# Flamingo block on one core: OT and W ahead of the second expert's down products in the second turn, the third expert's down product in the third turn

## What was changed

In the second turn (turn.second) the split of OT comes right behind the gate on VectorE, and W comes behind dn0 on TensorE, ahead of dn2; the rounding of OT comes ahead of the second expert's weights on ScalarE. The third expert's silu products gate_up(4) and gate_up(5) come between and behind the two residual adds. Its rounded activations come at the end of the turn on ScalarE; their split, the split of the last four chunks of W2 on VectorE, and the down product itself (dn4, now an item "late" in bank 7) come in the third turn, with the bias sum and the store of that row tile. On ScalarE the normalising of the next duo changes places with the rounding of the third expert's W1.

```diff
 PLAN
-    + [("O0", 0, "this"), ("O1", 2, "this"), ("xT0", 1, "next"), ("xT1", 3, "next"), ("vnorm", 4, "next")]
+    + [("O0", 0, "this"), ("O1", 2, "this"), ("xT0", 1, "next"), ("xT1", 3, "next"), ("vnorm", 4, "next"), ("late", 7, "third")]
...
 SP
+                if turn.third:
+                    sp.wait_ge(y_ready, 1)
+                    sp.dma_start(out_v[0], tile_rows[:, 0, :]).then_inc(y_stored, 16)
...
 POOL
-                if turn.second:
+                if turn.third:
                     pool.wait_ge(b2_loaded, 16)
-                if turn.prev:
+                    pool.wait_ge(w_lo, CHUNKS)
+                    pool.wait_ge(coefs_moved, 16 * pieces_before(1))
+                    bias_sum(0, turn_of(1))
+                    taken(pool, turn, "late")
+                    add_bias(0, turn_of(1))
+                    pool.wait_ge(y_ready, 1)
+                if turn.prev and not turn.second:
                     pool.wait_ge(coefs_moved, 16 * pieces_before(D))
                     bias_sum(0)
...
 ACT
+                def round_silu():
+                    for i in (4, 5):
+                        sca.wait_ge(acted, 2 * (D - 1) + i - 3)
+                        round_act(i, silu_u[:, i % 2])
...
+                if turn.next and turn.kind == "mid":
+                    normalise(D + 1)
                 if turn.second:
                     round_weights(W1 + 2 * KC, W2, 3)
-                if turn.next and turn.kind == "mid":
-                    normalise(D + 1)
...
                 if turn.second:
+                    round_output()
                     round_weights(W2 + KC, W2 + 2 * KC, 4)
...
-                if turn.this and turn.kind != "first":
+                if turn.this and turn.kind != "first" and not turn.second:
                     round_output()
-                if turn.prev:
-                    for i in (4, 5):
-                        sca.wait_ge(acted, 2 * (D - 1) + i - 3)
-                        round_act(i, silu_u[:, i % 2])
+                if turn.prev and not turn.second:
+                    round_silu()
...
+                if turn.second:
+                    round_silu()
...
 DVE
+                if turn.third:
+                    split_act(4, silu_u[:, 0], 1)
+                    split_act(5, silu_u[:, 1], 1)
                 if turn.prev and turn.kind != "tail":
                     split_act(0, act_t[:, 0])
                     split_act(1, act_t[:, 1])
                 if turn.second:
                     split_weights(W1 + 2 * KC, W2)
+                if turn.third:
+                    split_weights(W2 + 2 * KC, CHUNKS)
...
+                if turn.third:
+                    free = full(dve, turn, "late")
+                    taken(dve, turn_of(1), "dn2")
+                    v.scalar_tensor_tensor(tile_rows[:, 0, :], bank[BANK["late"]][:], tile_coefs[:, 0, 2 * NE - 1:2 * NE],
+                                           tile_rows[:, 0, :], ALU.mult, ALU.add).then_inc(free, 1)
...
                 if turn.second:
+                    split_output()
                     split_weights(W2 + KC, W2 + 2 * KC)
...
-                if turn.second:
-                    split_weights(W2 + 2 * KC, CHUNKS)
                 if turn.prev and turn.kind != "tail":
                     combine()
...
+                    add_attention(0)
+                    if turn.second:
+                        gate_up(4)
+                    add_attention(1)
+                if turn.second:
+                    down(0)
+                    down(2)
+                    gate_up(5)
...
 PE
+                def do_late():
+                    dst = item("late")
+                    pe.wait_ge(w_lo, CHUNKS)
+                    pe.wait_ge(act_ready, 8)
+                    done("late", down_chain(dst, NE - 1, 0))
...
                 if turn.next:
                     turn_x()
                     do_value_norm()
+                if turn.third:
+                    do_late()
...
                     do_down(0)
                     if turn.kind != "tail":
                         do_rank()
-                    for i in (1, 2):
-                        do_down(i)
-                    if turn.kind != "last":
-                        do_down(3)
+                    if not turn.second:
+                        do_down(1)
+                        do_down(2)
+                        if turn.kind != "last":
+                            do_down(3)
                 if turn.this:
...
-                if turn.prev:
+                if turn.second:
+                    do_down(2)
+                elif turn.prev:
```

More of the change, by code:

```diff
@@ L92, in in_turn @@
                 break
-            absent = item in ("dn1", "dn3", "dn5") and len(turn.tiles) < 2
-            n += b == bank and present(kind, turn.kind) and not absent
+            absent = item in ("dn1", "dn3", "dn5") and len(turn.tiles) < 2 or item == "dn4" and turn.second
+            n += b == bank and (turn.third if kind == "third" else present(kind, turn.kind)) and not absent
         return n
@@ L128, in __init__ @@
         def __init__(self, kind, D, second=False, general=False):
-            self.kind, self.D, self.second, self.general = kind, D, second, general
+            self.kind, self.D, self.second, self.third, self.general = kind, D, second, D == 2, general
             self.this, self.next, self.prev = (present(k, kind) for k in ("this", "next", "prev"))
@@ L534, in body @@
                 for k in turn.tiles:
+                    if turn.second:
+                        break
                     sp.wait_ge(y_ready, k + 1)
@@ L644, in finish, with add_bias @@
                     taken(pool, turn, f"dn{2 * (NE - 1) + u}")
+                    add_bias(u)
+                def add_bias(u, turn=turn):
                     row = tile_rows[:, turn.tiles[u] % ROW_TILES, :]
@@ L651, in add_rows, with bias_sum @@
                                     ALU.add).then_inc(rows_added, 1)
-                def bias_sum(u):
+                def bias_sum(u, turn=turn):
                     for e in range(NE):
@@ L697, in body @@
                     add_rows(0)
-                elif turn.prev:
+                elif turn.prev and not turn.second:
                     if len(turn.tiles) > 1:
@@ L1166, in next_keys, with gate_up, add_attention, split_act @@
                                     ALU.mult).then_inc(free, 1)
-                def split_act(i, src):
+                def gate_up(i):
+                    dve.wait_ge(silu_tanh, 2 * (D - 1) + i - 3)
+                    for m in range(2):
+                        k = 2 * (i - 4) + m
+                        ins = v.tensor_scalar(silu_u[:, i % 2, m, :], bank[BANK[f"up{i}"]][:, m * 2 * U:(m + 1) * 2 * U],
+                                              un_up[:, NE:NE + 1], b1_half[:, k:k + 1], ALU.mult, ALU.add)
+                    ins.then_inc(bank_free[BANK[f"up{i}"]], 1)
+                    taken(dve, turn, f"up{i}")
+                    v.scalar_tensor_tensor(silu_u[:, i % 2], act_t[:, i % 2], 1.0, silu_u[:, i % 2],
+                                           ALU.add, ALU.mult).then_inc(acted, 1)
+                def add_attention(u):
+                    free = full(dve, turn, f"W{u}")
+                    v.scalar_tensor_tensor(x1[:, u, :], bank[BANK[f"W{u}"]][0:U, :], un_on[0:U, 0:1], xr[:, u, :],
+                                           ALU.mult, ALU.add).then_inc(free, 1)
+                    taken(dve, turn, f"W{u}")
+                    norm_stats(u, x1, ln2_st, ln2_mv, ln2_stats, ln2_mean, 2 * D + u + 1)
+                def split_act(i, src, D=D):
                     e, half = divmod(i, 2)
@@ L1658, in do_down, with down_chain @@
                         pe.wait_ge(act_ready, 6 * (D - 1) + 2 * e + 2)
-                    done(f"dn{i}", split_chain(dst[:], [(lambda s, k=k: act[:, s, e, k, at:at + P],
-                                                              lambda s, k=k: w_split[:, W2 + e * KC + k, s, :])
-                                                             for k in range(KC)]))
+                    done(f"dn{i}", down_chain(dst, e, at))
+                def down_chain(dst, e, at):
+                    return split_chain(dst[:], [(lambda s, k=k: act[:, s, e, k, at:at + P],
+                                                 lambda s, k=k: w_split[:, W2 + e * KC + k, s, :]) for k in range(KC)])
+                def do_late():
[3 more added lines that the diff above has]
+                    done("late", down_chain(dst, NE - 1, 0))
                 def do_rank():
@@ L1818, in body @@
                     if turn.general:
-                        for name in ("xT0", "xT1", "gram_down", "up5"):
+                        for name in ("xT0", "xT1", "gram_down", "late"):
                             pe.wait_ge(bank_free[BANK[name]], turn.before(name))
```

## The computation

```python
x = x + tanh(g_xattn) * attention(layernorm(x), ctx, w_q, w_k, w_v, w_out, mask)   # 32 heads of 16, 8 KV groups
h = layernorm(x)
ratio = mean(|h[:, 16:]|) / (mean(|h[:, :16]|) + 1e-8)                # per batch row, spread over s
gate = softmax([h, ratio] @ gate_w + gate_b); two largest, renormalised, of each batch row's first position
out_e = act_e(h @ w1[e] + b1[e]) @ w2[e] + b2[e]                      # act: tanh, gelu, silu; all 512 wide
x = x + tanh(g_ffn) * (top_0 * out_j0 + top_1 * out_j1)
```

## Baseline

| | |
|---|---|
| time, median of 3 (lowest to highest) | 449.17 us (448.95 to 449.58) |
| profiled execution: time, span | 445.19 us, 443.5 us |
| PE busy | 411.8 us (93%), 3493 matmuls |
| DVE, ACT, POOL busy | 308.8 (70%), 232.9 (53%), 173.5 us (39%) |
| mean granted TensorE clock | 0.991 of full |
| chain that ended last | PE 71%, DVE 15%, ACT 5%, POOL 4% |

### Its profile

The page is one execution under the profiler, slowest core; times in us unless marked ns, Lnnn a source line. Parts: engine busy times, 40 slices in busy tenths (PEclk is TensorE's granted clock), DMA queues, the critical chain, the costliest instruction groups (busy, mean ns, idle before and its releaser), DMA issues.

```text
span 443.5 us, 9451 instructions
## 1 busy us (share of the span) xinstructions
PE 411.8 (93%) x3493; PEld 319.8 (72%) x3493; DVE 308.8 (70%) x830; ACT 232.9 (53%) x478; POOL 173.5 (39%) x264
## 2 busy tenths in 40 slices
PE   1887999968999999999999999999999999999995
PEld 1786799834889459975799559985888558855952
DVE  4668978796767559484785848487758569495774
ACT  3456658980686235940578324960696037713620
POOL 7424115005250466206850356406250575039170
PEclk9999999996999999999999999999999999999999
DMA  8779130100402012300231002300200012001101
GB/s 283 270 290 289 23 108 2 47 2 1 132 3 48 1 37 88 78 6 0 66 91 48 2 26 73 100 8 24 86 2 9 1 37 96 0 2 42 49 3 52
DMA packets 24252, 28.00 MB, mean 63 GB/s; under 512 B 14888, under 2 KB 15112, under 8 KB 23688
## 3 DMA queue, kind: packets, MB, share of 16 engines
q1 hardware_dynamic: 23768, 21.03, 17.2%
q10 hardware_dynamic: 432, 6.30, 3.7%
HBM read 19.40 MB, written 3.67 MB: 52 GB/s over the span
## 4 chain that ended last, share of the span: by engine, by line
PE 71%; DVE 15%; ACT 5%; POOL 4%; issue 2%; DMA 1%; SPq 0%; DVEq 0%; ACTq 0%; POOLq 0%
PE bank L1545 19%; PE bank L1547 19%; PE bank L1546 19%; PE bank L1556 3%; DVE w_slots L996 2%; PE bank L1524 2%; PE bank L1589 2%; DVE probs L1102 2%; PE bank L1575 2%; DVE top L1099 2%; POOL probs L670 1%; DVE sums L1111 1%; PE bank L1533 1%; PE bank L1595 1%; DMA x_sb<-x 1%
## 5 line engine op out<-in xcount | busy, mean ns | idle before, releaser
L656 POOL TENSOR_TENSOR w_slots<-b_sb,tile_coefs 128x512 f32<-128x512 f32 x39 | 41.1, 1055 | 150.9 <-DMA tile_coefs<-coefs 148.8
L1545 PE MATMUL bank<-hT,w_slots 128*128 128x224 f16 x384 | 99.4, 259 | 0.1
L1547 PE MATMUL bank<-hT,w_slots 128*128 128x224 f16 x384 | 99.4, 259 | 0.0
L1546 PE MATMUL bank<-hT,w_slots 128*128 128x224 f16 x384 | 99.4, 259 | 0.0
L1545 PE MATMUL bank<-w_slots,act 128*128 128x512 f16 x168 | 63.7, 379 | 1.6 <-DVE act L1174 1.6
L938 ACT ACTIVATE h<-x,ln_r 112x512 f32<-112x512 f32 x16 | 13.0, 813 | 97.9 <-POOL ln_r L694 97.9
L1547 PE MATMUL bank<-w_slots,act 128*128 128x512 f16 x168 | 63.7, 379 | 0.0
L1546 PE MATMUL bank<-w_slots,act 128*128 128x512 f16 x168 | 63.7, 379 | 0.0
L670 POOL TENSOR_TENSOR probs<-probs,sum_rec 112x512 f32<-112x512 f32 x31 | 32.0, 1064 | 49.8 <-DVE sum_rec L1113 49.8
L1135 DVE SCALAR_TENSOR_TENSOR tile_rows<-bank,tile_coefs,tile_rows 128x512 f32<-128x512 f32 x40 | 29.1, 748 | 19.4 <-PE bank L1547 13.9
L1545 PEld LDWEIGHTS bank<-hT,w_slots 128*128 128x128 f16 x384 | 38.7, 101 | 0.7 <-issue 0.3
(11 more groups left out here) (225 smaller groups left out, 950.0 us busy)
## 6 DMA issues: line engine op xcount, KB each, us to landing
w_slots<-w ACTq DMA_DIRECT2D x2, 3072.0 KB, 11.3
x_sb<-x SPq DMA_DIRECT2D x8, 448.0 KB, 3.7
xr<-x SPq DMA_DIRECT2D x8, 448.0 KB, 4.6
out<-tile_rows SPq DMA_DIRECT2D x14, 256.0 KB, 2.0
ctx_sb<-ctx_rows SPq DMA_DIRECT2D x32, 64.0 KB, 3.1
VB<-v_sb SPq DMA_DIRECT2D x128, 4.0 KB, 1.8
w_slots<-wq SPq DMA_DIRECT2D x1, 1024.0 KB, 6.7
w_slots<-wo SPq DMA_DIRECT2D x1, 1024.0 KB, 8.5
```

The costliest lines, as they stand in the source:

```text
L656: g.tensor_tensor((b2_part if e else b2_sum)[:, u, :], b2_sb[:, e, :], tile_coefs[:, turn.tiles[u] % ROW_TILES, e:e + 1].broadcast_to([P, ...
L1545: t.matmul(dst, left(0), right(0), start=i == 0, stop=False)
L1546: t.matmul(dst, left(0), right(1), start=False, stop=False)
L1547: last = t.matmul(dst, left(1), right(0), start=False, stop=i == len(pairs) - 1)
```

## A guess before measuring

The prediction took VectorE's queue ahead of OT's split, for which TensorE idles 4.1 us, to bound the second turn. Its sum, 9.6 - 1.2 - 2.6 - 0.8 = 5.0 us gained, gave 444.2 us, range 441.2 to 447.4.

## Measured

New time over old: 0.9844, so faster.

| | before | after |
|---|---|---|
| time, median of 4 (lowest to highest) | 449.06 us (446.33 to 449.58) | 441.99 us (439.93 to 442.36) |
| ratio, 95% interval | | 0.9844 (0.9813 to 0.9876) |
| profiled execution: time, span | 445.19 us, 443.5 us | 441.72 us, 440.0 us |

The kernel is 7.07 us faster; by the interval the gain is 5.6 to 8.4 us. The two profiled executions differ by only 3.5 us of span, since the one of before was quicker than the four timed runs of its kernel in the table.

What follows compares the result with a forecast made beforehand.

Steps and rivals of the forecast that it cites:

- OT and W earlier: Second turn: OT split right behind the gate on VectorE, W ready in time; second row block's statistics 9.6 us earlier.
- The give-back: Three costs set against the 9.6 us: 1.2 us ScalarE, 2.6 us TensorE, 0.8 us VectorE.
- ScalarE's silu rounding: ScalarE rounds the silu activations ahead of the next turn's hT copies; 1.2 us given back.
- the late product: Third expert's 12 products move into the third turn, where TensorE carries the chain; 2.6 us given back.
- 0.8 us for VectorE: Third turn: extra splits of 1.27 + 2.73 us and a 0.75 us addition, mostly hidden; 0.8 us shows.
- The clock: Second turn, TensorE after its idle: W's first products take 0.43 instead of 0.22 us; full clock after the change.
- The strongest way to slower: Third turn: VectorE's extra 4.8 us all on the path, lower clock costs 2.8 us; 451.0 us, slower 0.06.

## Afterwards

### Why the prediction was right, and what it left out

**The main cause.** The forecast was 444.2 us and the kernel takes 441.99, a gain of 7.07 us (5.6 to 8.4). The second turn now ends earlier: h, ScalarE's normalised rows of the second row block, with which the next turn's work begins, starts 10.15 us sooner behind the first turn's h, and the third turn gives 3.81 us back. Two things stood in the way of h and of the turn behind it: VectorE's split of OT (the attention output) and so TensorE's W (its product) came behind work that nobody needed yet, and the third expert's product had to be done before the third turn could start. A third, GpSimd's bias sum, ended just early enough in the kernel before: it was done at 110.15 us, and the norm of the second block then still waited 0.44 us for VectorE.

```profile
108.89 1.26 POOL L662 TENSOR_TENSOR w_slots<-w_slots 128x512 f32<-128x512 f32 x1
...
111.91 0.19 POOL L689 TENSOR_TENSOR ln_r<-ln_mv,eps_col 112x1 f32<-112x1 f32 x1 [0.44 <-DVE ln_mv L975]
```

The change moves all three, and without any one of them its gain doesn't show in the times. With OT and W early but the third expert left at the end of the second turn, the kernel took 450.52 us, 0.5% more than the kernel before; with the third expert moved but OT and W at their old places 446.44 us, 0.2% less, which is not clear of nothing; with only the bias sum put back ahead of the norm 449.01 us, 0.1% more.

**OT and W earlier: the term was right.** The prediction expected the second row block's statistics 9.6 us sooner; they came 10.15 us sooner, and h with them. Its list of VectorE's items (OT 1.5 us, weights 2.7, activations 1.3, two adds with a gate product between them) ran with no gap, from 92.54 to 103.3 us, and TensorE's W was ready in time at the full clock.

**What the sum left out.** From the statistics it went straight on to h and never asked what GpSimd does there. With the bias sum back ahead of the norm, its coefficients had landed only at about 101.7 us and it took 6.2 us, until 107.90; h then starts 52.34 us behind the first turn's h instead of 46.65. So the term of 9.6 us held only because the change moves that sum as well. The prediction did not reason about it: in this the forecast was lucky. The row to read was GpSimd's queue between VectorE's statistics and ScalarE's h.

**The give-back: right in size.** The prediction took 1.2 us for ScalarE's silu rounding, 2.6 us for the late product and 0.8 us for VectorE, 4.6 in all; the third turn gave back 3.81 us. Cutting the late product from 12 products to 1 returned 1.62 us at the third turn's h and brought a new wait of 0.6 us, so it is paid nearly in full (11 x 0.215 = 2.4 us). ScalarE's rounding, 1.21 us ahead of the copies, fits TensorE's waits for the context copy and the probabilities, 1.8 us against 0.3 before; no run took it out by itself. VectorE's 4.75 us more were hidden: they fill an idle stretch ahead of the split of the next x, 5.34 us long before and 0.63 us after, and that split came 22.37 us behind h instead of 22.16.

**The clock.** The prediction counted the lower level of TensorE's clock inside its 9.6 us and gave it no term of its own. In the kernel before with the idle 4.1 us filled by useless products, W ran at the full clock, and the time fell by 0.42% (0.14 to 0.70%). With the bias sum behind the norm as well it fell by 1.07% (0.65 to 1.49%), and h came 2.72 us sooner, about what 13 products of W save at 0.22 instead of 0.43 us. By this run some 2.7 of the 10.15 us are the clock's, and a good part of the gain could be had without reordering OT: a filled stall and one sum out of the way.

**The strongest way to slower** was the third turn's extra VectorE work all on the path and a new fall of the clock. Neither happened: the granted clock is 1.00 from 90 to 135 us, and TensorE never waited for VectorE in the 56 us behind h.

**What stays open.** The sum of the prediction was 5.0 us, the traces account for 6.34 us up to the third turn, and 7.07 us are measured. In 25 runs of the kernel before on one chip those with a mean granted clock of 0.991 or 0.992 took 446.3 to 448.3 us and those with 0.982 to 0.986 took 447.7 to 451.2; the changed kernel's four runs have 0.992 to 1.000. So some of the gain beyond the traces may lie in stretches at the lower clock that the profiled execution of before doesn't have; how much, and what the change does about them, isn't shown.

### What to carry to other kernels

A stretch that ends in a chain over several engines is only as early as the last queue on it: follow the chain engine by engine (here VectorE's statistics, GpSimd's norm, ScalarE's h, TensorE's next turn) and look in each for work that stands ahead of it without being needed. Moving one item out of one queue can be worth nothing, or less, until the others are clear. Test a bundle of moves by putting back one at a time.

### What the runs showed of the hardware

In the changed kernel's third turn three tiny operations of VectorE, 0.15 to 0.17 us in the second turn, take 1.01, 1.24 and 1.17 us, and each ends within 0.03 us of a bias operation of GpSimd that began just before it (timelines of the two engines; the 0.15 us operation between the first two falls into GpSimd's pause from 131.63 to 131.71 us).

```profile
130.64 1.01 DVE L1467 TENSOR_TENSOR gt<-sc 112x2 f32<-112x2 f32 x1
131.57 0.15 DVE L1468 TENSOR_TENSOR gt<-sc 112x2 f32<-112x2 f32 x1
131.76 1.24 DVE L1469 TENSOR_TENSOR wins<-gt 112x2 f32<-112x2 f32 x1
...
133.17 1.17 DVE L1472 TENSOR_SCALAR wins<-wins 112x2 f32<-112x2 f32 x1
```

```profile
130.59 1.04 POOL L665 TENSOR_TENSOR w_slots<-b_sb,tile_coefs 128x512 f32<-128x512 f32 x1
131.71 1.27 POOL L671 TENSOR_TENSOR w_slots<-w_slots 128x512 f32<-128x512 f32 x1
133.06 1.26 POOL L655 TENSOR_TENSOR tile_rows<-tile_rows,w_slots 128x512 f32<-128x512 f32 x1
```

The three take 2.9 us more than usual, as if the moved bias sum held VectorE up; here that lay in time in which TensorE carried the turn. The Trainium skill, "SBUF — State Buffer", section Terms, says that the two engines share a port pair which one of them holds for a whole instruction while the other is fully blocked. The trace agrees for the three operations that end as GpSimd's do, but not every operation of VectorE is held: a reciprocal at 128.55 us took its usual 0.16 us, and the addition that reads a bank at 129.24 us its usual 0.75, both while GpSimd worked on the same sum.

In the kernel with OT and W early but the third expert left in the second turn, TensorE stood 7.9 us at one product whose operands were late, with the next turn's transposes and scores behind it. The Trainium skill, "PSUM — Partial Sum Buffer", section Engine vs sequencer instructions, says that matmuls start and complete in program order; the trace agrees, with 0.46 us of work in the 6 us from 104 to 110 us.
